# Attention stage: scores four units later, one of four block copies per head on GpSimd instead of a DMA

### What is the reference?

```python
def _L2_gnn_ref(h, W, adj):            # h [32, 256, 128], 4 heads of 32
    qkv = h @ W
    qkv = qkv.reshape(Bn, Nn, 3, H, HEAD_DIM).transpose(2, 0, 3, 1, 4)
    q, k, v = (qkv[0], qkv[1], qkv[2])
    mask = jnp.where(adj == 0, -jnp.inf, 0.0)
    scores = jnp.einsum('bhid,bhjd->bhij', q, k) / np.sqrt(HEAD_DIM) + mask
    attn = jax.nn.softmax(scores, axis=-1)
    out = jnp.einsum('bhij,bhjd->bhid', attn, v)
    return out.transpose(0, 2, 1, 3).reshape(Bn, Nn, OUT_DIM)
...
x = _layernorm(x + _L2_gnn_ref(x, L2_gnn_W, adj), axis=-1)
```

### What does the change do?

The scores (and all that follows them) move four units later against the projections: the first unit's scores of pair t-1 now stand at unit 4 of pass t, so each engine's loop needs three passes of lag instead of two. Q and K are projected at units 1 and 2 instead of 0 and 1. V of a pair is projected one pass later, at unit 6 instead of 3 of its own pass, and copied at unit 7; Q therefore no longer waits for the copy of the V that was computed just before it. Of the four blocks of each head, the one whose source and destination partitions are the same (block r = head h) is written by a GpSimd copy of 32 partitions x 1024 elements, and only twelve DMAs per pair remain. GpSimd's list per pass becomes: broadcast of the reciprocals of the first graph, two block copies, the copy of X, broadcast of the second graph, two block copies.

```diff
--- before.py
+++ after.py
@@ -189,7 +189,7 @@
                   "z1_copied", "z1_low", "gates_ready", "gates_read", "prod", "c_done", "tc_ready", "h_new",
                   "h_high", "h_done"]
         names += ["xs_a", "q_pe", "k_pe", "v_pe", "q_hi", "k_hi", "q_lo", "k_lo", "v_c", "stk00", "stk01", "stk10", "stk11", "s_done",
-                  "max_on", "mx", "ex", "tp", "tp_a", "tp_d", "av", "rc", "rc_b", "rc_t", "rc_c", "av_c"]
+                  "max_on", "mx", "ex", "tp", "tp_a", "tp_d", "al_on", "al", "av", "rc", "rc_b", "rc_t", "rc_c", "av_c"]
         names += ["xs_e", "xqv", "xq_c", "xv_c", "xq_l", "xv_l", "z_done", "z_c", "lr", "e_done", "e_c",
                   "tr_e", "sm_e", "exd", "att", "tr_a", "at_c",
                   "xs_o", "vt", "vt_c", "vt_h", "vt_l", "yt", "yt_c", "o_pe", "bs", "nm", "aggr_on", "st3", "lgo", "rso", "o_fin", "out0", "out1"]
@@ -222,9 +222,9 @@
 
             return j // 2 % 2, j // 4, j % 2
 
-        Q_AT, K_AT, V_AT, V_COPY_AT = 0, 1, 3, 6
-
-        EXP_LAG, TURN_LAG, RC_LAG, AV_LAG, RC_COPY_LAG, OUT_LAG = 1, 3, 2, 5, 6, 7
+        Q_AT, K_AT, V_AT, V_COPY_AT = 1, 2, 6, 7
+
+        S_LAG, EXP_LAG, TURN_LAG, RC_LAG, AV_LAG, RC_COPY_LAG, OUT_LAG = 4, 5, 7, 6, 9, 10, 11
         ACT_TURNS = (1, 4, 6)
 
         def turned(j, by_act):
@@ -235,10 +235,15 @@
         N_ACT = len(ACT_TURNS)
         N_DVE = 8 - N_ACT
 
+        PARTS = ((0, 2), (0, 3), (1, 2), (1, 3))
+
+        def back_of(j, lag):
+
+            return 1 - (j - lag) // 8
+
         def unit(t, u, j, lag, total):
 
-
-            back = 1 if j >= lag else 2
+            back = back_of(j, lag)
             if isinstance(t, int) and not 0 <= t - back < total:
                 return None
             return t - back, (u - back) % 2, (j - lag) % 8
@@ -377,7 +382,9 @@
                 for h in range(HEADS):
                     if h % 2 == 0 and past(t, 2):
                         sp.wait_ge(s["s_done"], 8 * t + (2 * (h // 2) - 10))
-                    for r, (q, w) in enumerate(((0, 2), (0, 3), (1, 2), (1, 3))):
+                    for r, (q, w) in enumerate(PARTS):
+                        if r == h:
+                            continue
                         sp.dma_start(stk[r * DH:(r + 1) * DH, u, :, h, :].bitcast(F32),
                                      spl[h * DH:(h + 1) * DH, u, q:w + 1:w - q, :].bitcast(F32))\
                             .then_inc(s[f"stk{h // 2}{u}"], 16)
@@ -443,26 +450,50 @@
                     pool.tensor_tensor(w_lo[:, q % 2, j], w_stage(q)[:, j], w_hi[:, q % 2, j].bitcast(F32),
                                        ALU.subtract).then_inc(s["w_l"], 1)
 
+            def spread(t, u, k, b):
+                old = older(t, u, k, 3, T)
+                if old:
+                    t1, _, _ = old
+                    pool.wait_ge(s["rc"], 2 * t1 + (b + 1))
+                    if past(t1, 1):
+                        pool.wait_ge(s["rc_t"], 2 * t1 + (b - 1))
+                    for r in range(2):
+                        one = den[:, 4 * b + r:4 * b + r + 3:2, 4:6].rearrange("p x (h o) -> p x h o", o=1)
+                        heads = lambda v: v.rearrange("p (x h c) -> p x h c", x=2, h=2)
+                        ins = pool.tensor_tensor(heads(rc_r(b, r)), one.to_broadcast([P, 2, 2, DH]),
+                                                 heads(ones[:, :]), ALU.mult)
+                    ins.then_inc(s["rc_b"], 1)
+
+            def align(t, u, k, hp):
+                old = older(t, u, k, 1, T)
+                if old:
+                    t1, u1, _ = old
+                    for name in ("q_hi", "k_hi", "q_lo", "k_lo"):
+                        pool.wait_ge(s[name], t1 + 1)
+                    pool.wait_ge(s["xs_a"], t1 + (2 if hp and inside(t, T) else 1))
+                    if past(t1, 2):
+                        pool.wait_ge(s["rc_b"], 2 * t1 + (hp - 3))
+                    if past(t1, 2):
+                        pool.wait_ge(s["s_done"], 8 * t1 + (2 * hp - 10))
+                    for h in (2 * hp, 2 * hp + 1):
+                        pool.sem_inc(s["al_on"], 1)
+                        q, w = PARTS[h]
+                        at_p = slice(h * DH, (h + 1) * DH)
+                        pool.tensor_copy(stk[at_p, u1, :, h, :], spl[at_p, u1, q:w + 1:w - q, :].bitcast(F32))\
+                            .then_inc(s["al"], 1)
+                        pool.wait_ge(s["al"], 4 * t1 + (h + 1))
+
             def attend(t, u, k):
+                spread(t, u, k, 0)
+                align(t, u, k, 0)
                 if inside(t, T):
                     pool.wait_ge(s["ln2"], t + 1)
                     if past(t, 2):
                         pool.wait_ge(s["v_pe"], t - 1)
                     pool.tensor_copy(xs_r(u), X[:, cols(t, W)]).then_inc(s["xs_a"], 1)
-                for lag, b in ((2, 1), (1, 0)):
-                    old = older(t, u, k, lag, T)
-                    if old:
-                        t1, _, _ = old
-                        pool.wait_ge(s["rc"], 2 * t1 + (b + 1))
-                        if past(t1, 1):
-                            pool.wait_ge(s["rc_t"], 2 * t1 + (b - 1))
-                        for r in range(2):
-                            one = den[:, 4 * b + r:4 * b + r + 3:2, 4:6].rearrange("p x (h o) -> p x h o", o=1)
-                            heads = lambda v: v.rearrange("p (x h c) -> p x h c", x=2, h=2)
-                            ins = pool.tensor_tensor(heads(rc_r(b, r)), one.to_broadcast([P, 2, 2, DH]),
-                                                     heads(ones[:, :]), ALU.mult)
-                        ins.then_inc(s["rc_b"], 1)
-            over(pool, T, 2, attend, 4)
+                spread(t, u, k, 1)
+                align(t, u, k, 1)
+            over(pool, T, 3, attend, 4)
             copies("ln3", "xqv", "xs_e")
             pool.wait_ge(s["xqv"], T)
 
@@ -704,7 +735,7 @@
 
             def attend(t, u, k):
                 for j in range(8):
-                    w = unit(t, u, j, 0, T)
+                    w = unit(t, u, j, S_LAG, T)
                     if w:
                         t0, _, j0 = w
                         r = parts(j0)[2]
@@ -747,11 +778,12 @@
                             dve.wait_ge(s[hi], t + 1)
                             if past(t, 2):
                                 for g in range(2):
-                                    dve.wait_ge(s[f"stk{g}{u}"], k * 128)
+                                    dve.wait_ge(s[f"stk{g}{u}"], k * 96)
+                                dve.wait_ge(s["al"], 4 * t - 4)
                             dve.scalar_tensor_tensor(spl[:, u, 2 * x + 1, :], bank[x][:, :], scale,
                                                      spl[:, u, 2 * x, :].bitcast(F32), ALU.mult, ALU.subtract)\
                                 .then_inc(s[lo], 1)
-            over(dve, T, 2, attend, 4)
+            over(dve, T, 3, attend, 4)
             dve.wait_ge(s["av_c"], 2 * T)
             norm("3", lambda t, u: dve.tensor_tensor(v_r(u), X[:, cols(t, W)], att_out[:, cols(t, W)], ALU.add))
 
@@ -1005,21 +1037,24 @@
                         act.wait_ge(s["rc_t"], 2 * t3 + (b + 1))
                         act.activation(att_out[:, cols(t3, W)][:, b * N:(b + 1) * N], bank[7][:, b * N:(b + 1) * N],
                                        ACT.Copy).then_inc(s["rc_c"], 1)
-                    if j == V_COPY_AT and inside(t, T):
-                        act.wait_ge(s["v_pe"], t + 1)
-                        if past(t, 2):
-                            act.wait_ge(s["av"], 2 * (t - 1))
-                        act.activation(vr(u), bank[0][:, :], ACT.Copy).then_inc(s["v_c"], 1)
+                    old = older(t, u, k, 1, T)
+                    if j == V_COPY_AT and old:
+                        tv, uv, _ = old
+                        act.wait_ge(s["v_pe"], tv + 1)
+                        if past(tv, 2):
+                            act.wait_ge(s["av"], 2 * (tv - 1))
+                        act.activation(vr(uv), bank[0][:, :], ACT.Copy).then_inc(s["v_c"], 1)
                     for at_j, pe_done, hi, x, scale in ((Q_AT, "q_pe", "q_hi", 0, DH ** -0.5),
                                                         (K_AT, "k_pe", "k_hi", 1, 1.0)):
                         if j == at_j and inside(t, T):
                             act.wait_ge(s[pe_done], t + 1)
                             if past(t, 2):
                                 for g in range(2):
-                                    act.wait_ge(s[f"stk{g}{u}"], k * 128)
+                                    act.wait_ge(s[f"stk{g}{u}"], k * 96)
+                                act.wait_ge(s["al"], 4 * t - 4)
                             act.activation(spl[:, u, 2 * x, :], bank[x][:, :], ACT.Copy, scale=scale)\
                                 .then_inc(s[hi], 1)
-            over(act, T, 2, attend, 4)
+            over(act, T, 3, attend, 4)
             norm("3")
 
             def edges(t, u, k):
@@ -1249,27 +1284,36 @@
```

(31 more changed lines are left out.)

### What does the profiler show before the change?

One profiled execution on the slowest core, in us unless ns is written; L12 is line 12 of the kernel. 1 busy time (PEld: TensorE's weight loads), 2 busy tenths in 40 slices (PEclk: granted clock), 3 DMA queues, 4 the chain that ended last, 5 costly groups with the idle time before them and its releaser, 6 DMA issues. The chain is left out here.

```text
span 952.4 us, 16946 instructions
## 1 busy us (share of the span) xinstructions
PE 835.4 (88%) x4880; PEld 640.0 (67%) x4880; DVE 677.1 (71%) x1679; ACT 638.2 (67%) x1454; POOL 84.6 (9%) x162
## 2 busy tenths in 40 slices
PE   5998798988999899999967768898888879898996
PEld 4663337887778799987842246566666644898896
DVE  5347795766798887786579747788778866556674
ACT  2556495555988777775546658888888859543486
POOL 1000001110001010000001001111111100112111
PEclk9998999999999999999989969999999989998899
DMA  3260001000000000000000076676667610000022
GB/s 100 77 215 34 0 0 45 1 0 2 22 1 1 23 1 1 1 1 1 1 0 0 8 170 131 143 169 146 146 149 171 147 37 0 1 0 1 23 67 89
DMA packets 42912, 50.58 MB, mean 53 GB/s; under 512 B 6384, under 2 KB 24944, under 8 KB 42352
## 3 DMA queue, kind: packets, MB, share of 16 engines
q1 hardware_dynamic: 41440, 49.57, 21.3%
q10 hardware_dynamic: 1296, 0.42, 0.3%
q0 software_dynamic: 128, 0.00, 0.0%
HBM read 12.21 MB, written 4.19 MB: 17 GB/s over the span
## 5 line engine op out<-in xcount | busy, mean ns | idle before, releaser
L970 ACT ACTIVATE ring<-bank,bl 128x512 f32<-128x512 f32 (+1 forms) x252 | 154.3, 650 | 58.6 <-PE bank L1079 57.9
L990 ACT ACTIVATE ring<-ring,den 128x256 f32<-128x256 f32 x256 | 127.6, 503 | 31.5 <-DVE den L716 31.5
L716 DVE CUSTOM_DVE_ANT_0 ring<-bank,mbias 128x256 f32<-128x256 f32 x256 | 97.8, 419 | 48.9 <-PE bank L1079 48.9
L1079 PE MATMUL bank<-stk 128*128 128x256 f32 x256 | 74.3, 373 | 28.2 <-DMA stk<-spl 27.4
L1079 PE MATMUL bank<-hl_hi,w_hi 128*128 128x512 f32 (+1 forms) x252 | 93.7, 372 | 5.1 <-DVE hl_lo L686 2.8
L1079 PE MATMUL bank<-hl_lo,w_hi 128*128 128x512 f32 (+1 forms) x252 | 93.4, 371 | 0.0
L1079 PE MATMUL bank<-hl_hi,w_lo 128*128 128x512 f32 (+1 forms) x252 | 93.2, 370 | 0.0
L1292 PE MATMUL bank<-ident,ring 128*128 128x128 f32 x512 | 79.4, 279 | 4.0 <-DVE pts L734 3.9
L1079 PEld LDWEIGHTS bank<-stk 128*128 128x128 f32 x256 | 42.2, 197 | 58.7 <-issue 25.4
L1079 PE MATMUL bank<-ring,cent 128*128 128x512 f32 x96 | 56.5, 677 | 19.7 <-DVE ring L702 10.1
L1292 PEld LDWEIGHTS bank<-ident,ring 128*128 128x128 f32 x512 | 59.1, 143 | 8.5 <-DVE pts L734 4.8
(11 more groups left out here) (212 smaller groups left out, 2099.9 us busy)
## 6 DMA issues: line engine op xcount, KB each, us to landing
stk<-spl SPq DMA_DIRECT2D x256, 128.0 KB, 2.4
ring<-in_x_tok SPq DMA_DIRECT2D x32, 128.0 KB, 2.1
X<-in_x_feat SPq DMA_DIRECT2D x4, 1024.0 KB, 9.7
out_x<-ring SPq DMA_DIRECT2D x32, 128.0 KB, 1.8
ring<-in_wih_t SPq DMA_DIRECT2D x4, 256.0 KB, 2.7
ring<-in_whh_t SPq DMA_DIRECT2D x4, 256.0 KB, 3.0
adjs<-in_adj SPq DMA_DIRECT2D x1, 256.0 KB, 3.0
adjt<-in_adj_t SPq DMA_DIRECT2D x1, 256.0 KB, 3.5
```

The source lines that it names most:

```text
L716: ins = dve.tensor_tensor_reduce(pr(j0)[:, h * N:(h + 1) * N], bank[3 + j0 % 2][:, h * N:(h + 1) * N], mbias[:, r, h, :], -1.0, -NEG, ALU. ...
L970: act.activation(ring[:, 2 * gate + u, 0:width], bank[2 * gate + u][:, 0:width], ACT.Tanh if gate == 2 else ACT.Sigmoid, bias=bl[:, p - 1, ...
L990: ins = act.activation(pr(j0)[:, h * N:(h + 1) * N], pr(j0)[:, h * N:(h + 1) * N], ACT.Exp, scale=-1.0, bias=den[:, j0, h:h + 1], accum_ou ...
L1079: return pe.matmul(o, l, r, start=first, stop=last)
```

### How long did it take before?

| | |
|---|---|
| time, median of 3 runs | 950.09 us (949.85 to 950.4) |
| the profiled execution: its own time | 954.22 us |
| the profiled execution: span of the trace | 952.4 us |
| attention stage in the trace (first to last score matmul) | 553.7 us to about 770 us |
| busy over the span: TensorE, VectorE, ScalarE, GpSimd | 88%, 71%, 67%, 9% |
| mean granted TensorE clock | 0.965 |
| DMAs of `spl` to `stk` | 256, 128 KB each, 2.4 us from issue to landing |

### What happened to the run time?

New time over old: 0.9732, so faster.

| | before | after |
|---|---|---|
| time, median of 4 runs | 950.25 us (949.85 to 953.46) | 926.45 us (924.46 to 928.73) |
| profiled execution: own time, span | 954.22 us, 952.4 us | 926.02 us, 924.2 us |
| TensorE, ScalarE, VectorE, GpSimd busy over the span | 88%, 67%, 71%, 9% | 90%, 69%, 73%, 16% |

The ratio is 0.9732, 95% interval 0.9708 to 0.9757: 2.7% faster, 23.8 us by the medians. The profiled execution of the kernel before was one of its slower ones, so the two spans differ by 28.2 us; 4 us of that are not in the medians.

What follows compares the result with a forecast made beforehand. TensorE sets the attention stage's pace, but not alone, with ScalarE and VectorE busy too. Of 25 us of waits 15 to 16 us return, less about 1 us for the first pair: 950 - 14 = 936 us, between 929 and 945.

Steps and rivals of the forecast that it cites:

- The direction: Whole kernel: faster than 950 us, with chances of faster 0.87, same 0.05, slower 0.08.
- the two waits: TensorE in the attention stage: 12.2 us for block DMAs and 5.7 us for ScalarE's V copy per 160 us; both should vanish.
- 25 us of waiting: TensorE over the attention stage's 16 pairs: 1.54 us a pair of waiting for block DMAs and V's copy.
- ScalarE at 94%: ScalarE's busy share if a pair took 12.3 us; working in order within a chain, it would make short waits grow.
- The discount: Attention stage: only 60 to 65% of the 25 us of waiting comes back as time, 15 to 16 us.
- a step taken wrongly: Q's projection in TensorE's list: Q now follows a V copy made a pass earlier, so its wait should vanish.
- The two parts of the sum: TensorE's block-DMA wait and its wait for V's copy, together 1.54 us a pair, 25 us over the stage.
- 1 us for the filling: Stage start: a loss of about 1 us, as the first pair's V no longer hides in the wait for first blocks.
- The strongest case for the other side: GpSimd: block copies take 2.4 us instead of 1.2, TensorE waits for broadcasts, a pair takes 14.3 us: 958 us; slower 0.08.

### Why was the prediction wrong?

**What made the kernel faster.** Two waits of TensorE ended together. In the kernel before it stood still 1.1 us a pair for the block DMAs and 0.5 us for ScalarE's copy of V ahead of Q. The pair went from 13.84 to 12.45 us. Once settled it went from 13.67 to 12.45 us. The longer way between the split of Q and K and the scores removed the DMA wait: with the lag and the GpSimd copies, but Q, K and V left at their old places, the kernel took 938.3 us (ratio 0.9846), and no DMA wait was left. That is 1.5% of the 2.7%, but only 0.3 us of the 1.22 us of a settled pair. The new places of Q, K and V gave the rest: from there to 926.45 us (ratio 0.9732), 0.9 us a pair. At the old places Q waited 1.0 us a pair for V's copy, and in the changed kernel it waits for nothing: the copy ends at 633.00 us in one pass, while the sixteen matmuls of the product with V, 1.0 us, which now stand between the unit of the copy and Q, keep TensorE at work until Q starts at 633.55 us.

**The direction and the two waits: right.** The prediction read both waits from the trace, 12.2 and 5.7 us in 160 us, and said that both would go. They did.

**The step that failed: how much of the waiting comes back as time.** It counted 25 us of waiting over the stage and took 60 to 65% of it, 15 to 16 us, since ScalarE at 94% would make short waits grow. Of TensorE's waiting, 2.0 us a pair before, 0.45 us a pair was left. ScalarE ran at 92.5% and did not hold the others up: only a wait of 0.4 us a pair for VectorE's maximum grew. In a settled pair the two named waits were 1.6 us (0.9 to 1.0 us for the DMAs, 0.7 us for V's copy), and 1.22 us, some three quarters, came back as time. Over 16 pairs that is 20 us, and 22 us at the 1.39 us of the average, instead of 15 to 16. The discount fitted another kernel: with the lag and the GpSimd copies at the old places, the DMA wait of 1.1 us a pair brought only 0.3 to 0.46 us a pair, and the whole program gained 15 us (938.3 us beside 953.2 us). There the wait for V's copy doubled to 1.0 us a pair, as the prediction feared.

**Why it did not happen here: a step taken wrongly.** The prediction said that Q would follow a copy of V made a pass earlier. It does not; the copy still stands two units ahead of Q, as before. That Q's wait would go was right, but for a reason that does not hold. What changed is TensorE's own list: a V product now lies between the copy and Q. With Q and K moved one unit ahead, so that Q stands before that product, and all else as in the changed kernel, Q waited 1.6 us a pair for V's copy and the kernel took 957.6 us, slower than before the change (ratio 1.0052). That edit also leaves one unit instead of two between the copy and Q. With Q, K and V at their old places (938.3 us) two units lie between, without the product, and there Q waited 1.0 us, the length of the product. The two parts of the sum therefore were not two costs to be added and discounted alike: the DMA wait had been hiding a lateness of ScalarE, and the new places cover it with work of TensorE's own.

**The ends of the stage: wrong by a few microseconds.** The prediction added 1 us for the filling and nothing for the end. In the two profiles the first eight units took 14.06 us before (553.71 to 567.77 us) and 11.3 us after, and the last pair's scores 13 us before (761.51 to 774.60 us, which is also where the stage's last scores start, not at about 770 us), with a single DMA wait of 3.4 us in it, and 9.5 us after. That is 6 us less, and the first scores start 1.6 us earlier. The profiled execution before was 4 us slower than the median, and where those 4 us lay is not shown, so these differences may be too large. Still, 20 us from settled pairs leave about 4 of the 23.8 us of the medians to the first passes and the ends, where the prediction had a loss of 1 us. So the miss of 10 us (14 forecast, 23.8 measured) is in about equal parts the share of the waiting and the ends. Part of the gain at the start is TensorE's clock: from 550 to 560 us, behind waits of 5.5 and of 0.3 us for the first blocks, its mean was 0.50 before and 0.81 after. Part of it is the GpSimd copies, which with the lag kept save about 3 us at the start (930.2 us without them, 926.45 us with them; the intervals of the ratios, 0.9714 to 0.9805 and 0.9708 to 0.9757, overlap, so that only the traces show it).

**GpSimd: right, with room.** The copy was estimated at 1.2 us and took 1.03 us; the engine is busy 12.5 us of 25 and TensorE never waited for it in the steady part. The strongest case for the other side, copies of 2.4 us, did not come up. Two of VectorE's instructions kept their lengths beside a GpSimd three to four times as busy as before: the copy to `pts` 677 ns before and 676 ns after, the maximum 419 and 418 ns. The Trainium skill ("GPSIMD Engine Reference", "Key points") says that GpSimd shares its SBUF interfaces with VectorE and contends with instructions in a 2-port mode or with two SBUF inputs. Neither of these two has two SBUF inputs (both read a bank of PSUM, the maximum also the mask in SBUF), and the trace shows no slowing of them. Whether either ran in a 2-port mode no run here shows.

**What the copies are worth by themselves.** In the steady part nothing, once the lag is there: without them a pair took 12.44 us, with them 12.45. Without the lag and at the old places they removed the DMA wait and gained 0.1 us a pair on average and nothing in a settled one (13.77 us, 13.67 before), because Q's waits for the copies of V and X and a wait for VectorE took its place; the 0.8% that they brought came from the first passes and the ends (944.8 us, ratio 0.9917). The Trainium skill ("DMA: Bandwidth & Descriptors", "Rules for kernel authors") advises to issue a DMA early and wait for it late, so that its fixed cost overlaps; the trace of the kernel with the lag and all sixteen DMAs agrees, with 16 issues of 0.6 us and 2.4 us to landing and no DMA wait in the steady part. The distance has to be there: the new places with the GpSimd copies and without the lag took 965.0 us (ratio 1.0086), since a pair's first blocks, 6 us after the split, came after the scores that wanted them, and since TensorE's clock was lower in a part of the stage.

**What stays open.** That the product with V between the copy and Q is the cause, and not the more even spread of TensorE's work over the units that comes with it, is argued from the two lists and from the two sizes, 1.0 us each; no run tells these apart. The kernel before with its DMAs and only V's bank changed was not tried.

### What carries over to other kernels?

In a pipeline of engines with fixed lists, a wait that you remove shows the lateness that it was hiding: ask which engine is late at the next hand-over, and whether the waiting engine has work of its own to put in front of it. Price a change of lag and a change of order together: here, with the GpSimd copies in all three kernels, the lag alone gained 1.5%, the order alone lost 0.9%, and both gained 2.7%. Before moving work off a transfer queue, check whether the transfer can be given more distance: without the lag the copies on GpSimd gained 0.8% and left the settled pair as long as it was (13.77 and 13.67 us), and with the lag they helped only where the pipeline fills. Take a pair's time from settled passes, and price the first and the last pass by themselves.

### What did the runs show of the hardware?

The granted clock of TensorE, 1.00 in the steady windows of the kernel before and of the changed one, fell to a mean of 0.93 in some 25 us windows of the two kernels with the GpSimd copies, later places and no lag (Q, K, V and V's copy at units 1, 2, 4 and 7, 968.4 us, and at units 1, 2, 6 and 7, 965.0 us), where TensorE had waited for blocks. In the second of them, just behind a wait of 1.81 us, the two matmul records of Q took 2.08 us at the lower of the two levels (1.2 GHz), against 1.13 us a pass later, behind the wait of 1.75 us that ended at 645.84 us:

```profile
629.64 0.50 PE L1105 MATMUL bank<-stk 128*128 128x256 f32 x2 [1.81 <-DVE den L740]
...
632.30 2.08 PE L1105 MATMUL bank<-ring,wqkv 128*128 128x512 f32 x2
...
647.92 1.13 PE L1105 MATMUL bank<-ring,wqkv 128*128 128x512 f32 x2
```

So a part of what those two runs lost is the clock, but not all: in the second the clock was 1.00 from 670 to 745 us, and a pair still took 14.5 us. In the first the pairs took 16.0 and 14.6 us in turn over most of the stage. In the changed kernel with Q and K one unit earlier, TensorE waited 1.6 us in every pass, and the clock stayed at 1.00 in all windows from 570 to 745 us. Why one wait was followed by the lower clock and the next was not, these runs don't tell.

Where the stage fills, the clock was lower in the kernel with the longer wait for the first blocks. The kernel before, which waited 5.5 us, and the changed one, which waited 0.3 us (the granted clock is the third number from the end):

```profile
550.00:560.00 10.00, 3.98 (x11) 2.65 (x12) 2.83 (x11) 2.66 (x9) 0.00 (x0) 0.50 0.76 168
```

```profile
550.00:560.00 10.00, 7.26 (x32) 4.57 (x31) 5.51 (x23) 5.99 (x20) 5.15 (x6) 0.81 0.80 178
```

In the kernel before, the first two score matmuls, behind that wait, took 0.80 us; two behind a DMA wait of 0.97 us at full clock, at 643.69 us, took 0.50 us.
